# A macaron layer (FFN, attention, MoE, FFN) on one core: the order of loads at the stage seams, the last expert tiles, and the attention rounds

## What was changed

Four parts, in the order of the code.

1. *FFN front.* `Last` also notes how many rows the last two tiles can't hold (`unwritten`). SP loads as many whole groups of x as that covers (`settled`: two groups after the MoE, none at the start) before its wait for the last scatters. The masks' load moves behind the eight loads of x.
2. *Attention's loads.* SP issues the identity, then waits, then the first two x loads, and only then the rotary table, output bias, mask and output weights, and the other x loads. ACT waits for the last scatters, too, ahead of the weights and the bias.
3. *The last chunk of the last expert.* PE signals each of the two tiles by itself, and sums the last one in another bank (that of tile 0, whose sum has been read by then, which costs a wait). ACT's reading of these two sums is left out. DVE multiplies the bias by the gate beforehand and adds the sums straight from PSUM, one instruction a tile.
4. *Attention's rounds.* Statistics and roots are made for two tiles every other round (four POOL instructions where there were three a tile), DVE's list is reordered, and PE's `project_o` goes from the last place with lag 7 to the third with lag 8.

```diff
 class Last (of the wait for the last scatters):
-        self.landed, self.asked = None, 0
+        self.landed, self.asked, self.unwritten = None, 0, 0
 ffn_front:
+    settled = last.unwritten // GC
 ...
-            if last.asked:
-                sp.dma_start(masks[:], consts[:, C_SAME:C_SAME + 2 * P + T]).then_inc(masks_in, 16)
+            if settled:
+                for g in range(settled):
+                    sp.dma_start(tiles(x_all, g), rows_of(x_in, g)).then_inc(x_in_s[g], 16)
                 last.wait(sp)
-            for g in range(0 if last.asked else 1, G):
+            for g in range(settled or 1, G):
                 sp.dma_start(tiles(x_all, g), rows_of(x_in, g)).then_inc(x_in_s[g], 16)
-            if not last.asked:
-                sp.dma_start(masks[:], consts[:, C_SAME:C_SAME + 2 * P + T]).then_inc(masks_in, 16)
+            sp.dma_start(masks[:], consts[:, C_SAME:C_SAME + 2 * P + T]).then_inc(masks_in, 16)
             sp.dma_start(raw[:], shared_w.rearrange("f p w -> p f w")).then_inc(w_in, 16)
 run_experts, POOL and PE:
-            last.asked = 32
+            last.asked, last.unwritten = 32, (NT - 2) * P
 ...
                 if f == 0:
                     pe.wait_ge(read_out, e * C + min(c, C - 1) + 1)
+                    if last_chunk(e, c):
+                        pe.wait_ge(read_out, e * C + READ0 + 1)
 ...
-                last.then_inc(down_done, 1)
+                    if last_chunk(e, c) and f == F_T - 1:
+                        last.then_inc(tail_summed, 1)
+                if not (last_chunk(e, c) and f == F_T - 1):
+                    last.then_inc(down_done, 1)
 run_experts, ACT:
-                    if ends_at(e, steps(e) - LAG + st):
+                    if ends_at(e, steps(e) - LAG + st) and not last_chunk(e, at_step(e, steps(e) - LAG + st)[1]):
                         read_sums(e, steps(e) - LAG + st, b)
 run_experts, DVE:
+            def add_tail(e, b, tiles):
+                dve.wait_ge(landed, e + 1)
+                dve.wait_ge(gates_set, e + 1)
+                for j in tiles:
+                    dve.tensor_scalar(tail_bias[:, j - (NT - 2)], db[:, b], gcol[:, b, j:j + 1], None, ALU.mult
+                                      ).then_inc(tail_biased, 1)
+                for j in tiles:
+                    dve.wait_ge(tail_biased, j - (NT - 2) + 1)
+                    dve.wait_ge(tail_summed, j - (NT - 2) + 1)
+                    dve.scalar_tensor_tensor(out_tile(e, b, j), ps_down[:, sum_at(e, len(chunks(e)) - 1, j), :], gcol[:, b, j:j + 1],
+                                             tail_bias[:, j - (NT - 2)], ALU.mult, ALU.add).then_inc(out_done, 1)
 attention, SP:
+            sp.dma_start(ident[:], consts[:, C_IDENT:C_IDENT + P]).then_inc(const_in, 16)
+            last.wait(sp)
+            load(0)
 ...
-            last.wait(sp)
-            for i in range(len(LOADS)):
+            for i in range(1, len(LOADS)):
                 load(i)
 attention, POOL:
-            def root(r):
 ...
+            def roots(r):
+                if r % 2 == 0:
+                    pair = slice(r % 4, r % 4 + 2)
+                    pool.wait_ge(stat_done, r + 2)
+                    if r >= 4:
+                        pool.wait_ge(a_done, r - 2)
+                    pool.tensor_scalar(neg_mean[:, pair], mv[:, pair, 0], -1.0, None, ALU.mult)
+                    pool.tensor_scalar(mv[:, pair, 2], mv[:, pair, 1], EPS, None, ALU.add).then_inc(own_var, 1)
+                    pool.wait_ge(own_var, r // 2 + 1)
+                    pool.tensor_tensor(rs[:, pair], mv[:, pair, 1:3], neg_half[:], ALU.pow).then_inc(own_pow, 1)
+                    pool.wait_ge(own_pow, r // 2 + 2)
+                    pool.tensor_tensor(shift[:, pair], rs[:, pair], neg_mean[:, pair].unsqueeze(2).to_broadcast([P, 2, 2]),
+                                       ALU.mult).then_inc(rs_done, 1)
 ...
-            rounds([(10, row_roots), (1, root), (8, residual), (2, add_bo), (3, rotate)])
+            rounds([(10, row_roots), (0, roots), (8, residual), (2, add_bo), (3, rotate)])
 attention, PE:
-            rounds([(12, score), (6, turn_q), (7, numerators), (5, chunks), (6, last_chunk), (3, project_qk), (7, turn_o),
-                    (11, turn_h), (2, turn_a), (3, project_vg), (7, project_o)])
+            rounds([(12, score), (6, turn_q), (8, project_o), (7, numerators), (5, chunks), (6, last_chunk), (3, project_qk),
+                    (7, turn_o), (11, turn_h), (2, turn_a), (3, project_vg)])
 attention, ACT:
             act.dma_start(scale[:], w["norm1"]).then_inc(scale_in, 16)
+            last.wait(act)
             for k in range(K):
                 act.dma_start(w_raw[:, k], w["qkvg"][:, k]).then_inc(w_in[k], 16)
 attention, DVE:
+            def stats_of_pair(r):
+                if r % 2 == 0:
+                    if r >= 4:
+                        dve.wait_ge(stat_done, r - 2)
+                    for i in (r, r + 1):
+                        dve.wait_ge(loaded(i), 16)
+                        dve.bn_stats(stats[:, i % 4], x_all[:, tile(i)]).then_inc(stats_done, 1)
+                    wait_apart(dve, stats_done, r + 2)
+                    if r >= 4:
+                        wait_apart(dve, a_done, r - 2)
+                    for i in (r, r + 1):
+                        dve.bn_aggr(mv[:, i % 4, 0:2], stats[:, i % 4]).then_inc(stat_done, 1)
 ...
-            rounds([(8, add_out), (0, stat), (7, divide), (4, feature), (6, state1), (5, state0), (3, rotate), (7, split_o),
-                    (2, split_low), (3, add_vg_bias)], after=(1, weights_low))
+            rounds([(0, stats_of_pair), (8, add_out), (7, divide), (6, state1), (5, state0), (4, feature), (3, rotate),
+                    (7, split_o), (2, split_low), (3, add_vg_bias)], after=(1, weights_low))
```

More of the change, by code:

```diff
@@ L1016, in is_last, with last_chunk, sum_at @@
             return e == E - 1 and j >= NT - 2
+        def last_chunk(e, c):
+            return e == E - 1 and c == len(chunks(e)) - 1
+        def sum_at(e, c, t):
+            return 0 if last_chunk(e, c) and t == NT - 1 else t
         def out_tile(e, b, j):
@@ L1130, in down @@
                     pe.wait_ge(read_out, e * C + min(c, C - 1) + 1)
+                    if last_chunk(e, c):
+                        pe.wait_ge(read_out, e * C + READ0 + 1)
                 for t in range(t0, t1):
                     at = slice((t - t0) * P, (t - t0 + 1) * P)
-                    last = product(pe, ps_down[:, t, :], [a[:, st % A_RING, at] for a in (act_hi, act_lo)],
+                    last = product(pe, ps_down[:, sum_at(e, c, t), :], [a[:, st % A_RING, at] for a in (act_hi, act_lo)],
                                    [w[:, f, IN * K * P:] for w in (w_hi, w_lo)],
-                                   f == 0 and t % 2 == 0, f == F_T - 1)
-                last.then_inc(down_done, 1)
+                                   f == 0 and (t % 2 == 0 or last_chunk(e, c)), f == F_T - 1)
+                    if last_chunk(e, c) and f == F_T - 1:
+                        last.then_inc(tail_summed, 1)
+                if not (last_chunk(e, c) and f == F_T - 1):
+                    last.then_inc(down_done, 1)
             def into(e, st, b):
@@ L1342, in add_chunk @@
                     c = at_step(e, st)[1]
-                    add_bias(e, b, c, range(*chunks(e)[c]))
+                    if last_chunk(e, c):
+                        add_tail(e, b, range(*chunks(e)[c]))
+                    else:
+                        add_bias(e, b, c, range(*chunks(e)[c]))
             def add_pair(e, p):
@@ L1463, in attention @@
         router_raw, router = s.sb("router_raw", [P, K, MOE_E]), s.sb("router", [P, K, MOE_E])
-        neg_half = s.sb("neg_half", [P, 2])
-        stats, mv = s.sb("stats", [P, 2, 6]), s.sb("mv", [P, 2, 4])
-        rs, shift = s.sb("rs", [P, 2, 2]), s.sb("shift", [P, 2, 2])
+        neg_half = s.sb("neg_half", [P, 2, 2])
+        stats, mv = s.sb("stats", [P, 4, 6]), s.sb("mv", [P, 4, 4])
+        rs, shift, neg_mean = s.sb("rs", [P, 4, 2]), s.sb("shift", [P, 4, 2]), s.sb("neg_mean", [P, 4])
         a = s.sb("a", [P, 2, D])
@@ L1534, in load @@
                                  ).then_inc(x_in_s[i][u], 16)
-            for dst, src in ((ident[:], consts[:, C_IDENT:C_IDENT + P]),
-                             (rope[:].rearrange("p q c j -> p q (c j)"), w["rope"]),
+            sp.dma_start(ident[:], consts[:, C_IDENT:C_IDENT + P]).then_inc(const_in, 16)
+            last.wait(sp)
+            load(0)
+            for dst, src in ((rope[:].rearrange("p q c j -> p q (c j)"), w["rope"]),
                              (bo[:], w["bo"].to_broadcast([P, D])),
@@ L1564, in _ @@
             Scope.free_left(nc)
-            def root(r):
-                u = r % 2
-                pool.wait_ge(stat_done, r + 1)
-                if r >= 2:
-                    pool.wait_ge(a_done, r - 1)
-                pool.tensor_scalar(mv[:, u, 2:3], mv[:, u, 1:2], EPS, None, ALU.add).then_inc(own_var, 1)
```

(30 more changed lines are left out.)

2 lines of the change are left out of this document (added).

## The program it belongs to

```python
x = x + 0.5 * ffn(layernorm(x), ...)
x = x + attention_and_moe(layernorm(x), ...)
x = x + 0.5 * ffn(layernorm(x), ...)     # same weights as the first

def ffn(x):        # expert choice: each of 16 experts takes its 512 best tokens
    scores = sigmoid(h @ gate_w.T)
    topk_score, topk_ids = top_k(scores.T, 512)
    xin = h[topk_ids]
    eo = (silu(xin @ gw + gb) * (xin @ up_w + up_b)) @ down_w + down_b
    out = zeros.at[topk_ids].add(eo * topk_score)
    return out + (silu(h @ sh_gate) * (h @ sh_up)) @ sh_down
```

## The kernel as it stood

| | |
|---|---|
| time, median of 3 runs | 2349.87 us (2348.94 to 2350.94) |
| the profiled execution | 2348.44 us, of which the span of instructions is 2346.6 us |
| mean granted clock of PE, share of full speed | 0.965 |
| PE busy | 2201.3 us (94%), 13660 matmuls |
| PEld busy | 1929.2 us (82%) |
| DVE busy | 1677.0 us (71%) |
| ACT busy | 901.1 us (38%) |
| POOL busy | 893.6 us (38%) |
| DMA | 228.06 MB, mean 97 GB/s |

### Its profile

One profiled execution on the slowest core, in us unless ns is written; L12 is line 12 of the kernel. 1 busy time (PEld: TensorE's weight loads), 2 busy tenths in 40 slices (PEclk: granted clock), 3 DMA queues, 4 the chain that ended last, 5 costly groups with the idle time before them and its releaser, 6 DMA issues. The chain is left out here.

```text
span 2346.6 us, 38035 instructions
## 1 busy us (share of the span) xinstructions
PE 2201.3 (94%) x13660; PEld 1929.2 (82%) x13660; DVE 1677.0 (71%) x3543; ACT 901.1 (38%) x1673; POOL 893.6 (38%) x925
## 2 busy tenths in 40 slices
PE   7998999999999599957999999969998999999998
PEld 5887888888889477746899999957887888888887
DVE  6775777777777588855766666646766777777776
ACT  5222333333333477732333333335222333333333
POOL 4211233333332599923444444443202332332332
PEclk9997999999999799968999999989998999999999
DMA  5003354354443411122334444352013444444442
GB/s 183 28 28 123 111 133 131 112 141 129 112 143 78 127 55 42 42 56 83 72 81 84 84 84 85 62 125 90 28 55 120 124 114 140 127 125 123 129 134 46
DMA packets 154108, 228.06 MB, mean 97 GB/s; under 512 B 33344, under 2 KB 104512, under 8 KB 153920
## 3 DMA queue, kind: packets, MB, share of 16 engines
q1 hardware_dynamic: 103664, 158.42, 21.5%
q0 software_dynamic: 39936, 55.93, 13.8%
q10 hardware_dynamic: 10320, 11.27, 1.4%
HBM read 171.16 MB, written 54.39 MB: 96 GB/s over the span
## 5 line engine op out<-in xcount | busy, mean ns | idle before, releaser
L1223 ACT ACTIVATE me_act_f<-me_in,me_bias 128x512 f32<-128x512 f32 (+1 forms) x192 | 119.0, 620 | 291.7 <-PE me_in L148 290.0
L1223 ACT ACTIVATE f2e_silu<-f2e_in,f2e_bias 128x512 f32<-128x512 f32 (+1 forms) x136 | 90.1, 663 | 341.5 <-PE f2e_in L148 293.6
L1223 ACT ACTIVATE f1e_silu<-f1e_in,f1e_bias 128x512 f32<-128x512 f32 (+1 forms) x136 | 90.2, 663 | 341.1 <-PE f1e_in L148 293.3
L146 PE MATMUL f1e_in<-f1e_xt_hi,f1e_w_hi 128*128 128x512 f32 (+1 forms) x544 | 208.9, 384 | 3.6 <-DVE f1e_xt_lo L1283 2.0
L146 PE MATMUL f2e_in<-f2e_xt_hi,f2e_w_hi 128*128 128x512 f32 (+1 forms) x544 | 208.8, 384 | 3.6 <-DVE f2e_xt_lo L1283 2.0
L148 PE MATMUL f2e_in<-f2e_xt_hi,f2e_w_lo 128*128 128x512 f32 (+1 forms) x544 | 208.1, 383 | 0.0
L148 PE MATMUL f1e_in<-f1e_xt_hi,f1e_w_lo 128*128 128x512 f32 (+1 forms) x544 | 207.9, 382 | 0.0
L147 PE MATMUL f2e_in<-f2e_xt_lo,f2e_w_hi 128*128 128x512 f32 (+1 forms) x544 | 207.7, 382 | 0.0
L147 PE MATMUL f1e_in<-f1e_xt_lo,f1e_w_hi 128*128 128x512 f32 (+1 forms) x544 | 207.5, 381 | 0.0
L146 PE MATMUL me_down<-me_w_hi,me_act_hi 128*128 128x256 f32 x640 | 183.4, 287 | 0.0
L147 PE MATMUL me_down<-me_w_lo,me_act_hi 128*128 128x256 f32 x640 | 179.7, 281 | 0.0
(11 more groups left out here) (460 smaller groups left out, 6996.2 us busy)
## 6 DMA issues: line engine op xcount, KB each, us to landing
f_raw<-in_ffn_w SPq DMA_DIRECT2D x256, 384.0 KB, 3.2
m_raw<-in_moe_w SPq DMA_DIRECT2D x64, 256.0 KB, 2.8
f1s_x_all<-in_x SPq DMA_DIRECT2D x8, 512.0 KB, 7.0
after_ffn<-f1s_out SPq DMA_DIRECT2D x8, 512.0 KB, 2.9
after_moe<-ma_x_all SPq DMA_DIRECT2D x32, 128.0 KB, 1.7
m_h<-ma_h SPq DMA_DIRECT2D x32, 128.0 KB, 1.7
f2s_x_all<-after_moe SPq DMA_DIRECT2D x8, 512.0 KB, 9.7
out<-f2s_out SPq DMA_DIRECT2D x8, 512.0 KB, 2.9
```

The lines of the kernel that those rows point to most:

```text
L146: pe.matmul(out, lh, rh, start=first, stop=False, skip_group_check=True)
L1223: act.activation(dst[:, st % 2, 0:n], ps_in[st % 2][0][:, 0:n], func, bias=bias[:, b, f:f + 1]).then_inc(silu_done, 1)
```

## Measured

The edit saved 0.57% of the run time.

The changed kernel takes 2335.19 us (median of 4 runs, 2334.06 to 2337.51) against 2349.41 before: a ratio of 0.9943, 95% interval 0.9927 to 0.9959, 14.2 us less. The forecast was 2333.6, 16.3 less. The profiled execution is the slowest of the four (2337.51, span 2335.6), and the one of before (2348.44) is faster than all four of its timed runs, so these two traces differ by 10.9 only.

A forecast was written before the change was run, and what follows sets the result against it. PE was busy 94% of the span, with POOL pacing steady attention by a small margin. Gains 2.6 + 4.0 + 1.2 + 3.0 + 3.5 + 2.0 = 16.3 took 2348.44 to 2332.1; plus 1.43, 2333.6 us, range 2324 to 2343.

The forecast's parts named there:

- Steady rounds: Last 20 attention rounds: paired roots relieve POOL, a pair falls from 13.46 to 13.1 us; 3.5 us gained.
- Rival B: Steady attention: PE isn't the floor, rounds close up to DVE's 12.1 per pair, 13 us instead of 3.5; chance 0.08.
- The lag: Attention rounds: output projection one round later removes PE's wait for `ot_lo`; its move costed at nothing.
- Rival C: Attention rounds: slower, `add_out` holds DVE up, 7.6 us per round, 20 steady rounds lose 21 us; chance 0.04.
- Ramp: Attention rounds 3 to 7: POOL without 0.9 of root per round, 4.7 us instead of 5.43; 3.0 us gained.
- End of attention: Last three attention rounds: the score fills the projection's wait for `ot_lo`, some 0.7 us each; 2.0 us gained.
- Tail: Program's end: last tiles added straight from PSUM, first scatter 1.25 us earlier; 1.2 us gained.
- Seam one: Seam into attention: constants and ACT's weights behind the scatter's wait, x starts 6.7 us earlier; 2.6 us gained.
- Seam three: Seam into second FFN stage: early x groups 4.9 us sooner, shared weights also about 4 sooner; 4.0 us gained.

The follow-up runs named there:

- e11: Changed kernel with the two matmuls zeroing the state banks issued 15 times each, keeping PE at work in the seam into attention; 2337.32 us.
- e10: Changed kernel with second FFN's shared weights sent earlier, DVE's statistics of tiles 2 and 3 later, and PE's zeroing matmuls issued nine times each; 2336.24 us.
- e1: Changed kernel with the whole attention part undone (single roots, old PE, DVE and POOL lists), loads and tail as changed; 2344.25 us.
- e7: Changed kernel with DVE's statistics of tiles 2 and 3 moved from the head of round 2 to its end; 2337.01 us.

## Looking back

### Why the prediction held, point by point

*Steady rounds*: the mechanism is shown (POOL paces, the pairs relieve it), the size was too small. I took 13.1 for a pair from PE's wait-free round of 6.51; all kernels with pairs settle at 6.45 to 6.46 a round, so even that row held small delays. With 19 rounds from 6.75 to 6.45 that is 5.6. Rival B would have had rounds near 6.05: with either list PE stayed at 6.45 without idle time, with DVE at 34.56 and 35.35 of 40 and POOL waiting, so PE is the floor of these rounds. The Trainium skill's rule in "Perfetto Trace Analysis", "Identifying the Most-Contended Engine", is not borne out here: the weight loads are busy 33.47 of 40, and no run got the sixth that this seems to leave.

*The lag*: PE's wait for `ot_lo` goes, as the forecast wrote, but the pairs alone remove it, too. Alone the lag puts a wait for `o` in its place (4.0 in 120 us) and still wins 2.5 in the steady rounds, where I had nothing for it; beside the pairs it costs and gives nothing there (122.72 against 122.61). Rival C didn't come: `add_out` waits up to 0.6 and PE never for it. Beside the pairs the lag's worth is at the end of attention and in the ramp.

*Ramp*: the failed step, 3.0 forecast, 0 measured. It has two terms. At the same clock the changed lists give 1.3 to 1.8 (77.27 to 75.95 and 75.49), less than 3.0, since the early rounds take 4.9 to 5.2 even with no fall of the clock (`e11`: 5.24, 5.24, 4.91), not the 4.7 I took. And PE's clock, 0.98 in the ramp before, is 0.92 or 0.93 in every trace with the new loads but the lag-only one and `e11`, which costs what was won; with PE at work until the first tile the ramp is 3.4 to 3.8 shorter. I forecast from durations at a clock that I took as given. In the changed kernel's trace PE had been busy 2.53 and 2.24 of 4 us ahead of the two falls in the ramp; but in the trace of before a stretch with 1.88 of 4 (818 to 822) passed without one. So PE's waits alone don't tell when it falls, and why two kernels escape the fall without extra work stays open. The Trainium skill ("TensorE: Matmul & The Clock Gate", Part 1) states that the throttled level is the default and activity lifts it; `e10` and `e11` agree: 0.50 at the first projections where the extra matmuls ended 6.32 us before the first tile, 1.00 where they reached it.

*End of attention*: 2.0 forecast, 0.9 and 2.5 measured, with a clock of 0.67 and 0.71. The ten traces with all the lists changed have 43.9 to 46.0, seven of them at most 44.3 and at 0.71; `e1`, with the old lists, has 46.1 at 0.67. So the sign holds, and the size hangs on the clock.

*Tail*: 1.2 forecast, 1.2 measured, at the end of the program in every trace (7.54 to 7.68 against 8.81).

*Seam one*: 2.6 forecast, 2.4 measured, with the steps as put: x issued 6.5 after PE's last matmul's start instead of 13.2, the scatter back at 3.8, and then the loads up to tile 3, which DVE's second pair of statistics waits for ahead of `split_low`. From the x issue to the end of that wait the forecast had 11.3, 9.6 of bytes and 1.7 fixed, which stands in no row; it took 12.1 (777.15 to 789.27). The pairs cost 0.9 of the seam, where I had 1.35 for the statistics. `e7`, with the second pair out of the way, wins only 0.4 of it; the rest probably lies with the first pair, whose four POOL instructions take 4.0 us in `e7` (785.46 to 789.48) against 1.5 for a single root in `e1` (782.02 to 783.48), but no run took that out.

*Seam three*: 4.0 forecast, 3.2 and 2.2 measured. I said that x groups and weights both come about 4 sooner; the x groups did (4.6), the weights came 3.2 and 2.8 sooner, and ACT waits for them. In the forecast they land 27.9 after the MoE's last matmul (1587.0 against 1559.09), in the traces at 28.6 and 29.1: the sum of start-up (the 2.8, which stands in no row) and bytes at the mean rate was 0.7 to 1.2 too short. The first expert matmul depends on the clock as well, so 3.2 and 2.2 are two draws out of 0.4 to 4.6 in the nine traces.

The sum came out near by luck in part: the steady rounds gave 2.1 more and the ramp 3.0 less.

### What to carry to other kernels

An engine whose timeline shows no idle entry can be the pacer though another is busier: what decides is which engine's relief moves the other's rounds, and a two-by-two of the parts shows it. Add its cells up over the whole stretch, too: here the part that wins the steady rounds by itself wins little of attention by itself. At a seam, moving a load ahead of a wait wins what the last load needed for the next step wins, not what the moved one wins; follow the queue to that last load. Before crediting PE time in a stretch behind a seam, look at the granted clock there, before and after.

### What the runs showed of the hardware

- The time goes with the mean granted clock from run to run of one kernel: 27 runs of the kernel before lie between 2342.64 (mean clock 0.969) and 2354.45 (0.961), about 1.5 us for each 0.001. Between kernels the mean clock says less: `e11` has 0.967 to 0.970 and is no faster than the changed kernel with 0.964 to 0.966, as its extra matmuls hold the clock up in the seam, too.
- It also falls where PE is busy without a pause: in the first trace's MoE PE was busy 38.95 of 40 us and had 0.91, in the second trace 1.00 at the same place. Of the two falls in these 40 us one began between 1148 and 1150, after a wait of PE of 1.05 that ended at 1146.03; the other began between 1164 and 1166, and PE had been busy without a pause from 1160 on.
- From the issue of the second of two scatters of 128 rows to the load that waits for both it took 3.8 us with little beside them, 7.4 beside 1.57 MB of loads from another queue, and 9.3 beside those and 0.7 MB of constants.
- The same small POOL instruction (L1575 before) took 0.27 and 0.78 us in two neighbouring rounds, and POOL did the same work in a pair of 13.46 or, with the lag only, in 13.2: no idle entry doesn't make a queue's time a constant.
